# Table lookup of the weights by row copies and two matmuls, with the third query and key part on GpSimd

## The chip, the cores and the metric

The kernel runs on one core of a Trainium2 chip. The metric is the device time of one launch in microseconds (us), the median of three runs. The core has TensorE (PE; its weight loads are shown as PEld), VectorE (DVE), ScalarE (ACT), GpSimd (POOL) and SyncE (SP), which here only issues transfers. Each engine works through its own instructions in order, and engines wait for each other on semaphores.

## What is computed

A transformer of six sublayers runs over 4096 tokens of 256 features: a mixture of experts, an attention with biases, the mixture again, a feed-forward layer whose weights are looked up, a second attention, and the looked-up layer again. The change lies in the projection of the first attention, which also looks up the weights for the later layers:

```python
# first attention: layernorm, then
q = x @ Wq.T + bq;  k = x @ Wk.T + bk;  v = x @ Wv.T + bv      # 4096 x 256, 16 heads
# looked-up layer: 16 table entries, three index matrices of 688 x 256
gate_w = lut[gate_idx];  up_w = lut[up_idx];  down_w = lut[down_idx]
```

The kernel keeps float32 accuracy. A float32 number is split into three bfloat16 parts (first, rest, rest of the rest) for queries and keys, and also for the table entries, so that matmuls with 0/1 operands reproduce them.

## The kernel before

The function `project_phase` runs twice, once per attention. Only its first run (`lookup` and `combine` set) is touched; the second run has neither lookup nor combination.

**Tiles.** The 4096 tokens are `TILES` = 8 tiles of 512. For a tile t, DVE first completes its rows: `combine_rows` adds four expert outputs to each token (`add_pair`, L113, eight instructions for each of two pairs), `find_moments` takes mean and variance (L558 to L565). POOL turns these into scale and shift (`rstd_of`, L340 to L345) and issues the gather transfers of the expert rows of a later tile (`gather`, L100). ACT normalises (L479). PE transposes the tile in two halves (`x_turn`, L377) into one PSUM bank; ACT copies each half out (`x_hi`, L485), and DVE takes what the copy left over (`x_lo`, L569), which frees the bank for the next half. PE then runs `project(t, m)` for m = 0 to 3 (two halves of q, two of k; six matmuls each, L368) and `values(t, half)` for two halves.

**Parts.** For every m, ACT writes the first part (`first`, L454), DVE the rest (`take_first`, L578), ACT the second part (`second`, L465), DVE the third (`third`, L585). SP stores the three parts of each m to DRAM (L318). ACT copies the values out (`copy_values`, L470).

**Lookup.** The three index matrices lie side by side as 128 partitions x 4608 columns: six chunks of 768, which SP loads (`load_idx`, L271 to L280) and ACT turns into bfloat16 (`read_idx`, L489), read as `PIECES` = 9 pieces of 512 columns. For a piece, DVE makes 16 masks, one per table entry (`masks`, L595: index equal to k), in a ring of eight. PE multiplies each mask by three diagonal matrices (`diag`, entry k times the identity, one per part): 48 matmuls of 128x512 into one PSUM bank (`look_up`, L411). ACT copies the sum out (`copy_found`, L495), and SP stores it (L284). Pieces 0 and 1 are done before the first tile; piece t+2 is done in tile t, a quarter at a time, for t = 0 to 6.

**Order.** The order on each engine is written out by hand. In tile t PE does the four projections, both halves of the values, two quarters of the lookup, `x_turn(t+1, 0)`, a quarter, `x_turn(t+1, 1)`, a quarter. ACT does `normalise(t+1)` first, then first and second parts, `x_hi(t+1, 0)` among them, the values, `x_hi(t+1, 1)`, `copy_found(t+2)`. DVE does the combination of tile t+1 with eight masks between its pairs, the moments, then rests and thirds with the other masks, `x_lo(t+1, 0)` and `x_lo(t+1, 1)` between them. POOL clears the padding of the value tile (`pads`, two memsets, L359 and L361) behind its last tile. At tile 7 SP also starts loading the first heads' queries and keys (`load_stack`). A block ends when all engines and all stores are done; the heads phase follows.

## Time and profile before

| | us |
|---|---|
| median of 3 runs | 2749.64 (2746.08 to 2749.93) |
| the profiled execution, its own time | 2749.25 |
| its span in the profile | 2747.5 |
| the touched phase (first projection, with the lookup) | from 457.4 to 680.5 of the span |
| start of `project(0, 0)`, of `project(7, 0)`, first matmul of the heads | 496.1, 663.8, 680.5 |

Busy time over the whole span: PE 88%, DVE 72%, ACT 54%, POOL 34%. How to read the views: a row of the order of time gives the start, the duration, engine, line, operation, output<-input and shape, xN for N like instructions merged, and in square brackets how long the engine had been idle before and what released it. A row of a stretch gives its length, then busy us (and number) of PE, PEld, DVE, ACT and POOL, the granted TensorE clock as a share of 2.4 GHz, the busy share of the DMA engines and GB/s. Idle time of an engine that isn't the bound costs nothing.

### The profile page before, as it was taken

The numbers are of one execution on the slowest core, as the hardware profiler recorded it, in microseconds if no ns is written. First come the engines' busy times: TensorE is split into PE (matmuls) and PEld (weight loads), VectorE is DVE, ScalarE is ACT, GpSimd is POOL, SyncE is SP. The second block draws the span as 40 slices with busy tenths as digits, with TensorE's granted clock in tenths as the row PEclk, the third lists the DMA queues.
The fourth block names the chain that finished last, engine by engine and source line by source line (L and its number), as shares of the span: only waits on it lengthen the run. The fifth ranks groups of instructions, "written<-read, shape, count | busy, mean of one in ns | idle before, by whom it ended". The sixth has DMA issues, their size and how long they took to land. (4 is left out here: it accounts for less than half of the span.)

```text
span 2747.5 us, 50426 instructions
## 1 busy us (share of the span) xinstructions
PE 2430.6 (88%) x15174; PEld 1583.9 (58%) x15190; DVE 1973.1 (72%) x5616; ACT 1474.8 (54%) x3654; POOL 939.3 (34%) x1304
## 2 busy tenths in 40 slices
PE   6996997898999999959969967996889999996998
PEld 4776995565233333547759956775633333345776
DVE  5885887776888887658858856764678888864544
ACT  3443663343578787624436633343637877773343
POOL 4774664112232232237746641110122232220000
PEclk8998998999799999979989988998879999998999
DMA  4546555565435455355465552322544455434010
GB/s 144 178 168 178 185 184 185 199 219 164 93 77 116 93 111 111 95 166 175 169 171 186 185 201 105 101 92 81 169 96 101 99 102 119 95 81 150 31 39 23
DMA packets 256413, 359.75 MB, mean 131 GB/s; under 512 B 43494, under 2 KB 205591, under 8 KB 250007
## 3 DMA queue, kind: packets, MB, share of 16 engines
q1 hardware_dynamic: 220822, 249.53, 34.9%
q0 software_dynamic: 35328, 106.99, 10.5%
q8 instruction: 132, 2.16, 0.4%
q14 instruction: 131, 1.07, 0.1%
HBM read 199.16 MB, written 156.47 MB: 129 GB/s over the span
## 5 line engine op out<-in xcount | busy, mean ns | idle before, releaser
L1299 DVE CUSTOM_DVE_ANT_0 attn_heads_masked_s<-attn_heads_s_ps,attn_heads_causal 128x768 bf16<-128x768 f32 (+7 forms) x1024 | 726.6, 754 | 137.2 <-PE attn_heads_s_ps L1101 121.6
L1218 ACT ACTIVATE attn_heads_probs<-attn_heads_st_ps 128x512 f32<-128x512 f32 (+3 forms) x1536 | 663.4, 494 | 227.5 <-PE attn_heads_st_ps L1120 213.6
L2123 POOL DMA_INDIRECT y_dram<-moe_expert_y_sb,moe_expert_rows_y x288 | 277.0, 962 | 187.9 <-ACT moe_expert_rows_y L2211 131.9
L1136 PE MATMUL attn_heads_o_ps<-attn_heads_probs,attn_v_sb 128*32 128x512 f32 (+3 forms) x3072 | 328.6, 500 | 0.6 <-POOL attn_heads_probs L1043 0.4
L1616 POOL DMA_INDIRECT xs_dram<-moe_route_xn,rows_at x256 | 263.9, 1031 | 96.9 <-issue 75.0
L1043 POOL TENSOR_SCALAR_AFFINE_SELECT attn_heads_probs<-attn_heads_probs 128x512 f32<-128x512 f32 x256 | 163.5, 638 | 360.3 <-ACT attn_heads_probs L1218 355.0
L1120 PE MATMUL attn_heads_st_ps<-attn_heads_more_st 99*128 99x512 bf16 x960 | 261.2, 329 | 0.1
L1101 PE MATMUL attn_heads_s_ps<-attn_heads_more_st 96*128 96x512 bf16 (+1 forms) x960 | 245.9, 334 | 8.0 <-DVE attn_heads_row_max L1299 4.3
L1120 PEld LDWEIGHTS attn_heads_st_ps<-attn_heads_more_st 99*128 99x128 bf16 x960 | 84.4, 97 | 212.2 <-ACT attn_heads_probs L1218 158.4
L2151 PE MATMUL moe_expert_gu_ps<-moe_w_hi,moe_expert_xT_hi 128*128 x576 | 189.0, 328 | 1.7 <-DVE moe_expert_xT_lo L2234 1.7
L2193 ACT ACTIVATE moe_expert_xT_hi<-moe_expert_xT_ps 128x256 fp32r<-128x256 f32 x288 | 110.9, 385 | 131.4 <-PE moe_expert_xT_ps L2137 130.4
L1101 PE MATMUL attn_heads_s_ps<-attn_stack 96*128 96x512 bf16 (+2 forms) x576 | 156.9, 357 | 26.9 <-DVE attn_heads_row_max L1299 11.2
L2151 PE MATMUL moe_expert_gu_ps<-moe_w_hi,moe_expert_xT_lo 128*128 x576 | 163.9, 285 | 0.0
L2151 PE MATMUL moe_expert_gu_ps<-moe_w_lo,moe_expert_xT_hi 128*128 x576 | 163.7, 284 | 0.0
L2511 ACT ACTIVATE lut_gate<-lut_g_ps 128x512 f32<-128x512 f32 x96 | 57.3, 597 | 192.9 <-PE lut_g_ps L2422 192.9
L1120 PE MATMUL attn_heads_st_ps<-attn_stack 99*128 99x512 bf16 (+3 forms) x576 | 159.5, 335 | 0.9 <-ACT attn_heads_probs L1218 0.7
L2234 DVE TENSOR_TENSOR moe_expert_xT_lo<-moe_expert_xT_ps,moe_expert_xT_hi 128x256 fp32r<-128x256 f32 x288 | 122.2, 424 | 50.4 <-ACT moe_expert_xT_hi L2193 46.4
L2589 DVE SCALAR_TENSOR_TENSOR lut_hid<-lut_gate,lut_u_ps 128x512 f32<-128x512 f32 x80 | 54.9, 686 | 134.5 <-PE lut_u_ps L2422 131.4
L2137 PE MATMUL moe_expert_xT_ps<-ident,moe_expert_x_sb 128*128 128x128 f32 x576 | 113.4, 280 | 37.7 <-DMA moe_expert_x_sb<-xs_dram 35.7
L1136 PEld LDWEIGHTS attn_heads_o_ps<-attn_heads_probs,attn_v_sb 128*32 128x32 f32 x3072 | 60.7, 108 | 123.0 <-issue 59.3
L2399 POOL TENSOR_TENSOR lut_var_eps<-lut_moments,eps 128x4 f32<-128x4 f32 x16 | 3.2, 198 | 372.7 <-DVE lut_moments L2570 372.7
L2241 DVE TENSOR_TENSOR moe_expert_hid<-moe_expert_gate,moe_expert_gu_ps 128x128 f32<-128x128 f32 x288 | 83.1, 289 | 64.9 <-ACT moe_expert_gate L2199 60.3
(277 smaller groups left out, 6097.6 us busy)
## 6 DMA issues: line engine op xcount, KB each, us to landing
moe_expert_x_sb<-xs_dram SPq DMA_DIRECT2D x288, 136.0 KB
attn_stack<-y_dram POOLq DMA_DIRECT2D x32, 512.0 KB, 5.5
o_dram<-attn_heads_oT SPq DMA_DIRECT2D x64, 256.0 KB, 3.7
lut_y_sb<-y_dram POOLq DMA_DIRECT2D x32, 512.0 KB, 5.8
moe_route_w_raw<-in_L_ffn_we_dram SPq DMA_DIRECT2D x96, 128.0 KB, 3.7
q_dram<-attn_proj_parts SPq DMA_DIRECT2D x32, 384.0 KB, 4.1
k_dram<-attn_proj_parts SPq DMA_DIRECT2D x32, 384.0 KB, 3.1
x_mid<-moe_route_x_sb SPq DMA_DIRECT2D x16, 512.0 KB, 2.9
```

Of the source, the lines that this page charges most:

```text
L1043: pool.affine_select(out=d, in_=d, compare_op=ALU.is_ge, fill=0.0, base=0, pattern=[[0, QUAD], [1, P]], channel_multiplier=-1).then_inc(ma ...
L1101: last = pe.matmul(s_ps[:, at + a // TILE, 0:w], q_st(r)[0:DEPTH, h, i * P:(i + 1) * P], k_st(r)[0:DEPTH, h, a:a + w], start=True, stop=True)
L1120: pe.matmul(st_ps[:, v % NB, 0:w], k_st(n % R)[0:ROWS, h, j * P:(j + 1) * P], q_st(n % R)[0:ROWS, h, first:first + w], start=True, stop=Tr ...
L1136: last = pe.matmul(o_ps[h * VW:(h + 1) * VW, use % OB, TILE - w:TILE], v_sb[:, at:at + VW], probs[:, G % NR, h, 0:w], start=(j == 0), stop ...
L1218: act.activation(probs[:, G % NR, h, 0:w], st_ps[:, v % NB, 0:w], ACT.Exp, scale=scale)\
L1299: dve.tensor_tensor_reduce(out=masked_s[:, use % 4, 0:w], in0=s_banks[:, at * TILE:at * TILE + w], in1=causal[:, SEQ - w:SEQ], scale=1.0, ...
L1616: pool.indirect_dma_start(xs_dram, bass.IndirectOffsetOnAxis(rows_at[:, n * SUB + s, k:k + 1], 0), xn[:, n % RX, s, :], None).then_inc(sca ...
L2123: pool.indirect_dma_start(y_dram, bass.IndirectOffsetOnAxis(rows_y[:, s % RI:s % RI + 1], 0), y_sb[:, s % AHEAD, :], None)\
L2137: last = pe.transpose(xT_ps[:, s % 2, kd * P:(kd + 1) * P], x_sb[:, s % AHEAD, kd * P:(kd + 1) * P], ident[:, :])
L2151: last = pe.matmul(gu_ps[:, s % 2, 0:D], a, b, start=(n == 0), stop=(n == len(pairs) - 1))
L2193: act.activation(xT_hi[:, s % RH, :, :].rearrange("p k t -> p (k t)"), xT_ps[:, s % 2, 0:D], ACT.Copy).then_inc(xh_ready, 1)
L2234: dve.tensor_tensor(xT_lo[:, s % RH, :, :].rearrange("p k t -> p (k t)"), xT_ps[:, s % 2, 0:D], xT_hi[:, s % RH, :, :].rearrange("p k t -> ...
```

## The change

In the first projection:

1. Each chunk of indices is stored to DRAM as bfloat16 and loaded back so that the four groups of 32 rows of a piece lie side by side, copied to each of four groups of 32 partitions (`store_idx`, `load_copies`). Partition group b tests the entries 4a+b: a unit (a quarter of a piece, 32 rows) takes four masks, so a piece still takes 16.
2. `pick` sums, for the 32 rows of a unit, all three parts of the found entry: four matmuls into 96 partitions of a new bank `p_ps`. ACT copies them out as bfloat16 (`copy_picked`), and one matmul with `join` adds the three parts and puts the rows in place in `w_ps`. A piece takes 16 + 4 matmuls in place of 48, and 4 + 1 ACT copies in place of 1.
3. The bank for `p_ps` is taken from the values: `v_ps` has one half-tile buffer, not two.
4. `third` moves from DVE to POOL; the `rest` ring has four buffers, not two.
5. The orders change: ACT does `normalise(t+1)` behind the values and `second(t, 1)`; before the first tile it does all index chunks and four units' copies ahead of `normalise(0)`; POOL clears the padding in tile 2.
6. The setup builds small `pick` and `join` matrices instead of `diag`.

```diff
-    TB = 1 if lookup else 2
+    TB, VB = (1, 1) if lookup else (2, 2)
+    RR = 4 if lookup else 2
...
-        v_ps = ps("v_ps", [P, 2, 2, D])
+        v_ps = ps("v_ps", [P, VB, 2, D])
...
+                def store_idx(c):
+                    sp.wait_ge(idx_ready, c + 1)
+                    sp.dma_start(idx_dram[:, c * 3 * D:(c + 1) * 3 * D], idx_b[:, c % 2, :]).then_inc(idx_stored[c % 2], 16)
+
+                def load_copies(piece):
+                    if piece >= PIECES:
+                        return
+                    chunks = -(-(piece + 1) * TILE // (3 * D))
+                    for r in range(2):
+                        if len(range(r, chunks, 2)):
+                            sp.wait_ge(idx_stored[r], 16 * len(range(r, chunks, 2)))
+                    if piece >= RC:
+                        sp.wait_ge(mask_ready, LUT * (piece - RC + 1))
+                    rows = idx_dram[:, piece * TILE:(piece + 1) * TILE].rearrange("(q r) c -> r q c", r=ROWS)
+                    for b in range(SETS):
+                        sp.dma_start(copies[b * ROWS:(b + 1) * ROWS, piece % RC, :, :], rows).then_inc(copies_loaded[piece % RC], 16)
...
+                    load_idx(1)
...
                     load_idx(CHUNKS - 1)
-                    for c in range(1, CHUNKS - 1):
+                    store_idx(0)
+                    load_copies(0)
+                    load_idx(2)
+                    store_idx(1)
+                    load_copies(1)
+                    for c in range(3, CHUNKS - 1):
                         load_idx(c)
+                        store_idx(c - 1)
+                    for c in range(CHUNKS - 2, CHUNKS):
+                        store_idx(c)
...
+                        if lookup and m == 0:
+                            load_copies(t + 2)
...
+                def third(t, m):
+                    pool.wait_ge(second_ready, 4 * t + m + 1)
+                    pool.tensor_tensor(parts[:, t % 2, m, part_at(2, m), :], rest[:, m % RR, :], parts[:, t % 2, m, part_at(1, m), :], ALU.subtract)\
+                        .then_inc(parts_ready, 1)
...
+                    pool.memset(join[:, :, :], 0.0).then_inc(join_zeroed, 1)
+                    rstd_of(0)
+                    for s in range(SUB):
+                        gather(SUB + s)
+                    for t in range(TILES):
+                        third(t, 0)
+                        if t + 1 < TILES:
+                            rstd_of(t + 1)
+                        third(t, 1)
+                        if t + 2 < TILES:
+                            for s in range(SUB):
+                                gather((t + 2) * SUB + s)
+                        third(t, 2)
+                        third(t, 3)
+                        if t == 2:
+                            make_pads()
...
+                    use = 2 * t + half
+                    if use >= VB:
+                        pe.wait_ge(v_ready, use - VB + 1)
...
+                def join_up(u):
+                    piece, q = divmod(u, SETS)
+                    pe.wait_ge(picked_ready, u + 1)
+                    if q == 0 and piece:
+                        pe.wait_ge(found_ready, piece)
+                    pe.matmul(w_ps[:, :], join[0:FOUND, q, :], picked[0:FOUND, u % 2, :], start=(q == 0), stop=(q == SETS - 1))\
+                      .then_inc(joined, 1)
+
+                def look_up(u):
+                    if u:
+                        join_up(u - 1)
+                    if u < UNITS:
+                        for a in range(HIGH):
+                            n = u * HIGH + a
+                            pe.wait_ge(mask_ready, n + 1)
+                            pe.matmul(p_ps[0:FOUND, :], pick[:, a, :, :].rearrange("p l r -> p (l r)"), mask[:, n % NM, :],
+                                      start=(a == 0), stop=(a == HIGH - 1)).then_inc(mask_used, 1)
...
                 if lookup:
-                    pe.wait_ge(diag_ready, LUT // 4)
-                    for quarter in range(4):
-                        look_up(0, quarter)
-                    for quarter in range(3):
-                        look_up(1, quarter)
+                    pe.wait_ge(pick_ready, 2)
+                    for u in range(SETS + 2):
+                        look_up(u)
                 x_turn(0, 0)
                 if lookup:
-                    look_up(1, 3)
+                    look_up(SETS + 2)
                 x_turn(0, 1)
+                if lookup:
+                    look_up(SETS + 3)
...
+                    act.wait_ge(idx_loaded[idx_slot(c)], 48 if c == CHUNKS - 1 else 48 * (c // (RI - 1) + 1))
+                    if c >= 2:
+                        act.wait_ge(idx_stored[c % 2], 16 * (c // 2))
+                    act.activation(idx_b[:, c % 2, :], idx_int[:, idx_slot(c), :], ACT.Copy).then_inc(idx_ready, 1)
+
+                def copy_picked(u):
+                    if u and u % SETS == 0:
+                        copy_found(u // SETS - 1)
+                    if u < UNITS:
+                        act.wait_ge(mask_used, HIGH * (u + 1))
+                        if u >= 2:
+                            act.wait_ge(joined, u - 1)
+                        act.activation(picked[0:FOUND, u % 2, :], p_ps[0:FOUND, :], ACT.Copy).then_inc(picked_ready, 1)
+
+                def some_picked(t, quarter):
+                    if lookup and (t + 2) * SETS + quarter <= UNITS:
+                        copy_picked((t + 2) * SETS + quarter)
...
+                    for c in range(2, CHUNKS):
+                        read_idx(c)
+                    for u in range(SETS):
+                        copy_picked(u)
                 normalise(0)
+                if lookup:
+                    for u in range(SETS, SETS + 2):
+                        copy_picked(u)
                 x_hi(0, 0)
+                if lookup:
+                    copy_picked(SETS + 2)
                 x_hi(0, 1)
                 if lookup:
-                    copy_found(1)
-                    for c in range(3, CHUNKS):
-                        read_idx(c)
+                    copy_picked(SETS + 3)
...
+                    if combine:
+                        first(t, 0)
+                        first(t, 1)
+                        second(t, 0)
+                        first(t, 2)
+                        copy_values(t, 0)
+                        first(t, 3)
+                        copy_values(t, 1)
+                        second(t, 1)
+                        if t + 1 < TILES:
+                            normalise(t + 1)
+                        some_picked(t, 0)
+                        second(t, 2)
+                        some_picked(t, 1)
+                        second(t, 3)
+                        if t + 1 < TILES:
+                            x_hi(t + 1, 0)
+                            some_picked(t, 2)
+                            x_hi(t + 1, 1)
+                            some_picked(t, 3)
+                        continue
...
+                def masks(u):
+                    piece, q = divmod(u, SETS)
+                    if q == 0:
+                        dve.wait_ge(copies_loaded[piece % RC], 16 * SETS * (piece // RC + 1))
+                    for a in range(HIGH):
+                        n = u * HIGH + a
                         if n >= NM:
                             dve.wait_ge(mask_used, n - NM + 1)
-                        dve.tensor_scalar(mask[:, n % NM, :], idx_b[:, piece * TILE:(piece + 1) * TILE], float(k), None, ALU.is_equal)\
+                        dve.tensor_scalar(mask[:, n % NM, :], copies[:, piece % RC, q, :], entry[:, a:a + 1], None, ALU.is_equal)\
...
+                    masks(0)
+                    masks(1)
                 if combine:
                     combine_rows(0, 0)
                 if lookup:
-                    masks(1, 0)
-                    masks(1, 1)
+                    masks(2)
+                    masks(3)
                 if combine:
                     combine_rows(0, 1)
                     find_moments(0)
                 if lookup:
-                    masks(1, 2)
-                    masks(1, 3)
-                if biased:
-                    dve.memset(ones[:, :].bitcast(F32), 1.0)
-                    dve.wait_ge(bv_hi_ready, 1)
-                    dve.tensor_tensor(bv_parts[:, 1, :], bv_row[:, :], bv_parts[:, 0, :].bitcast(F32), ALU.subtract)\
-                       .then_inc(bv_ready, 1)
+                    for q in range(SETS):
+                        masks(SETS + q)
...
+                    if combine:
+                        if t + 1 < TILES:
+                            combine_rows(t + 1, 0)
+                        take_first(t, 0)
+                        if t + 1 < TILES:
+                            combine_rows(t + 1, 1)
+                            find_moments(t + 1)
+                        take_first(t, 1)
                         some_masks(t, 0)
+                        take_first(t, 2)
                         some_masks(t, 1)
-                        combine_rows(t + 1, 1)
-                        find_moments(t + 1)
+                        take_first(t, 3)
+                        some_masks(t, 2)
+                        if t + 1 < TILES:
+                            x_lo(t + 1, 0)
+                        some_masks(t, 3)
+                        if t + 1 < TILES:
+                            x_lo(t + 1, 1)
+                        continue
```

## Rows read from the trace of the kernel before

**Rows 1.** Busy time by stretch: one plain tile, from project to project.
```profile
543.88:567.40 23.52, 21.90 (x113) 14.35 (x113) 18.22 (x52) 9.57 (x19) 3.61 (x7) 1.00 0.60 213
```

**Rows 2.** Order of time, PE: lookups and a gap in tile 1, tile 7.
```profile
531.49 5.13 PE L411 MATMUL attn_proj_w_ps<-attn_proj_mask,attn_proj_diag 128*128 128x512 bf16 x23 [0.16 <-issue]
538.44 2.76 PE L411 MATMUL attn_proj_w_ps<-attn_proj_mask,attn_proj_diag 128*128 128x512 bf16 x12 [1.39 <-DVE attn_proj_mask L595]
541.04 0.60 PE L377 MATMUL attn_proj_t_ps<-ident,attn_proj_xn 128*128 128x128 f32 x4
...
663.78 0.58 PE L368 MATMUL attn_proj_qk_ps<-attn_proj_xT_hi,attn_proj_w_hi 128*128 128x512 f32 x1
...
669.44 0.28 PE L368 MATMUL attn_proj_v_ps<-attn_proj_w_hi,attn_proj_xT_hi 128*128 128x256 f32 x1
```

**Rows 3.** Order of time, ACT: tile 1, and the values of tile 7.
```profile
531.05 2.08 ACT L479 ACTIVATE attn_proj_xn<-attn_proj_x_sb,attn_proj_shift,attn_proj_rstd 128x256 f32<-128x256 f32 x4 [9.69 <-POOL attn_proj_shift L345]
534.52 0.63 ACT L465 ACTIVATE attn_proj_parts<-attn_proj_rest 128x512 bf16<-128x512 f32 x1 [0.24 <-DVE attn_proj_rest L578]
544.27 0.60 ACT L495 ACTIVATE attn_proj_found<-attn_proj_w_ps 128x512 f32<-128x512 f32 x1 [1.99 <-PE attn_proj_w_ps L411]
...
674.76 0.66 ACT L470 ACTIVATE attn_v_sb<-attn_proj_v_ps 128x256 f32<-128x256 f32 x2 [2.00 <-PE attn_proj_v_ps L368]
```

**Rows 4.** Order of time, DVE: before the first project, and in tile 1.
```profile
495.29 0.69 DVE L569 TENSOR_TENSOR attn_proj_xT_lo<-attn_proj_t_ps,attn_proj_xT_hi 128x512 fp32r<-128x512 f32 x1 [2.34 <-ACT attn_proj_xT_hi L485]
...
519.41 3.25 DVE L113 SCALAR_TENSOR_TENSOR attn_proj_x_sb<-attn_stack,cw_at,attn_proj_x_sb 128x256 f32<-128x256 f32 x8
...
538.10 1.70 DVE L595 TENSOR_SCALAR attn_proj_mask<-attn_proj_idx_b 128x512 bf16<-128x512 bf16 x8
```

**Rows 5.** Order of time before the first tile: SP, ACT and DVE.
```profile
471.46 0.47 SPq L280 DMA_DIRECT2D attn_proj_idx_int<-in_L_ffn_down_idx_dram  x1
472.95 0.47 SPq L273 DMA_DIRECT2D attn_proj_idx_int<-in_L_ffn_down_idx_dram  x1
476.10 0.84 ACT L489 ACTIVATE attn_proj_idx_b<-attn_proj_idx_int 128x768 bf16<-128x768 int32 x1 [2.68 <-DMA attn_proj_idx_int<-in_L_ffn_down_idx_dram]
485.00 1.41 DVE L558 BATCH_NORM_STATS2 attn_proj_stats<-attn_proj_x_sb 128x6 f32<-128x256 f32 x4
488.81 2.07 ACT L479 ACTIVATE attn_proj_xn<-attn_proj_x_sb,attn_proj_shift,attn_proj_rstd 128x256 f32<-128x256 f32 x4 [6.04 <-POOL attn_proj_shift L345]
```

**Rows 6.** A gap on PE in the second projection, and two stretches with their clock.
```profile
1937.60 0.77 PE L377 MATMUL attn_proj_t_ps<-ident,attn_proj_xn 128*128 128x128 f32 x4 [2.21 <-ACT attn_proj_xn L479]
...
1938.00:1941.00 3.00, 3.00 (x11) 2.31 (x10) 2.31 (x4) 2.20 (x6) 0.00 (x0) 0.50 0.00 0
681.00:714.00 33.00, 25.56 (x67) 5.24 (x66) 29.25 (x83) 2.94 (x5) 12.96 (x12) 0.50 0.63 109
```

**Rows 7.** Masks at 655 to 658 (min/median/max ns), POOL operations, one gather (us to landing).
```profile
L595 DVE TENSOR_SCALAR attn_proj_mask<-attn_proj_idx_b x8: 273/278/964, 655.6 to 657.7; 128x512 bf16<-128x512 bf16 x8
655.48 0.98 POOL L361 MEMSET attn_v_sb<- 128x512 f32 x1
648.49 6.93 POOL L359 MEMSET attn_v_sb<- 128x8192 f32 x1
L1066 POOL TENSOR_TENSOR attn_v_sb<-attn_v_sb,attn_heads_inv_all x24: 1272/1278/1296, 877.2 to 2455.7; 128x512 f32<-128x512 f32 x24
attn_stack<-y_dram POOLq DMA_DIRECT2D x32, 512.0 KB, 5.5
```

**Rows 8.** Costliest groups by line: the rest with a pointer operand, and without.
```profile
L578 DVE SCALAR_TENSOR_TENSOR attn_proj_rest<-attn_proj_qk_ps,attn_proj_b_col,attn_proj_parts 128x512 f32<-128x512 f32 x32 | 23.4, 748 | 34.9 <-ACT attn_proj_parts L454 33.3
L581 DVE TENSOR_TENSOR attn_proj_rest<-attn_proj_qk_ps,attn_proj_parts 128x512 f32<-128x512 f32 x32 | 21.4, 687 | 37.1 <-ACT attn_proj_parts L455 36.9
```

**Rows 9.** Order of time at the phase's end: the last key stores, the first matmul behind.
```profile
671.92 1.15 SPq L318 DMA_DIRECT2D k_dram<-attn_proj_parts  x2
680.55 1.33 PE L1101 MATMUL attn_heads_s_ps<-attn_stack 96*128 96x512 bf16 x4 [5.83 <-PEq L252]
```

179 lines of the change are left out of this document (91 added, 88 removed).

## The prediction, made before the changed kernel was run

> **What bounds the kernel now.** Only the first projection with its lookup changes, 457.4 to 680.5 us of the span, so I read that stretch: first busy time by stretch, then the order of time of each engine. A plain tile takes 23.52 us from project to project, and PE is busy for 21.90 of them at full clock, DVE for 18.22, ACT for 9.57, POOL for 3.61 [rows 1]. PE is the bound, and its one gap of 1.39 us waits for masks [rows 2]. The reader is to see that 48 lookup matmuls at 5.13/23 = 0.22 us each [rows 2] are 10.7 us of the tile. ACT stands idle for 9.69 us ahead of `normalise` [rows 3] and costs nothing there. Three times therefore make up the phase: the stretch before the first project, which starts behind the last `x_lo` at 495.29 + 0.69 = 496.0 [rows 4]; seven intervals to project(7, 0) at 663.78, 167.8 us [rows 2]; and 16.8 us from there to the first matmul of the heads at 680.55 [rows 9].
>
> **What is taken off the engines.** PE loses 28 of 48 matmuls a tile: 6.2 us. DVE loses four thirds of 0.69 us (their shape is that of the rest without a pointer [rows 8]). ACT gains four copies of 0.60 us [rows 3]. The masks keep their number, but their entry is now a pointer operand. A rest with a pointer takes 748 ns, one without 687 [rows 8]; so a mask should go from 1.70/8 = 0.21 us [rows 4] to 0.27, 1.0 us a tile. The other end, a mask that loses its fast form altogether, is 0.69 + 0.06 = 0.75. I take 0.27: the rows show only the small addition. By busy time alone a tile would fall to PE's 21.9 - 6.2 = 15.7 or DVE's 18.2 - 2.8 + 1.0 = 16.4. I don't forecast that, because the new order makes one chain through PE, ACT and DVE.
>
> **The chain of a tile, after.** From the start of project(t, 0), each step waiting for the one before:
> - four projections 669.44 - 663.78 = 5.66 [rows 2];
> - first half of the values (674.76 - 669.44)/2 = 2.66 [rows 2, 3]; as there is one bank now, PE waits for its copy, 0.66 + 0.04 [rows 3]; second half 2.66; its copy 0.70. Sum 12.3;
> - `second(t, 1)` 0.57 (0.63 less the overlap of neighbours), then `normalise(t+1)`, which now stands here, 2.0 [rows 3]. Sum 14.9;
> - `copy_found` 0.51 and the copy of the first unit 0.60 [rows 3]; PE's join and four picks 5 x 0.22 + 0.2 = 1.3. Sum 17.3. (The first unit's picks are done by 14, also if their masks wait for the new copies: SP issues those behind third(t, 0), at about 7, and a round trip is 3.15 [rows 5].)
> - the second unit's copy and `second(t, 3)` 1.1, `x_hi(t+1, 0)` 0.60 [rows 3], `x_lo` 0.73 [rows 4], transposes 0.64 [rows 2], `x_hi(t+1, 1)` 0.64, `x_lo` 0.73; hops 0.3. Sum 22.0.
>
> So 22.0 us in place of 23.5, although PE has lost 6.2: seven intervals 154.0, which is 13.8 less than 167.8. Beside the chain: the combination to the scale took 531.05 - 519.41 = 11.6 with eight masks in it [rows 3, 4]; without masks, with two rests (1.4) and a wait of at most one third on POOL (1.28 [rows 7]) it is 12.6, and `normalise` asks for it at 12.9. It is hidden by 0.3; more delay would count in full. The gathers stand behind third(t, 1) on POOL now, issued at 14 to 16; they land 5.5 later [rows 7], at 21.5, just as the next pairs need them: 0 to 2 us a tile, taken as 0 since take_first has 2 us of slack on ACT. Stores of m = 1 to 3 stand behind four more issues on SP, but their thirds come later than those.
>
> **The clock.** At 1937.60 PE had idled 2.21 us, and from 1938 to 1941 the granted clock was 0.50, 1.2 GHz [rows 6]. The chain above gives PE a gap of that size in every tile: 2.1 us from the first unit's picks to its copy, behind `normalise`. I take 3 us at the lower level in each tile, as there. They hold the join and four picks of two units: 1.1 us longer on the chain for one, 0.5 for the other, most of which hides behind ACT. Tile 23.6, seven intervals 165.4: 2.4 less than before. That leaves nearly nothing of the gain.
>
> **Before the first tile.** ACT now reads all six chunks before the first copy, and SP works them off in round trips. SP's chunk-5 loads end at 471.9 [rows 5], three issues of 0.47 later now: store 0 at 473.4. A load is seen 476.10 - 472.95 = 3.15 after its issue [rows 5], and I take that for a store too. Store 0 is in DRAM at 476.5; seven issues at 0.48; store 1 issues at 479.9, is in at 483.0; seven issues; chunk 3 lands at 489.1; its read 0.84 [rows 5]; store 3, for which chunk 5's buffer waits, in at 493.1; last read 493.9. Only then comes copy 0. Four units of copy, join and picks: 0.60 + 1.35 each; DVE's masks of unit 3 wait for unit 1, and behind them stand a pair (3.2) and 488.81 - 485.00 = 3.8 [rows 5] to the scale: `normalise(0)` at 504.0, done at 506.0; 1.1 for two copies; 4.9 for two units' join and picks (1.3 each), the transposes' halves and their copies beside and behind them: project(0, 0) at 512.0, 16 later than 496.0. Nothing hides this. The clock adds to it. PE starts this stretch from long idleness, and in a stretch of that kind, 681 to 714, it was busy for 25.56 of 33 us and stayed at 0.50 [rows 6]; picks and copies in turn keep it busy for 2.35 of 3.0, the same share. At that level the five matmuls take 1.1 longer per unit, 4 us on the way to project, and the first tile's 24 matmuls at 0.227 more cost 3.5 of their 5.4 until the clock rises: 16 + 7.5 = 23.5. Bounds 16 to 23.5; I take the upper, as the row nearest to it shows it. Setup on DVE is shorter and stays hidden.
>
> **After the last tile.** From project(7, 0): second(7, 1) ends at 12.9; three thirds of 1.28 on POOL (an operation of this shape took 1278 ns there [rows 7]) end at 16.8; issue 0.5; then 3.15 and 1 us to the heads: 21.4 against 16.8, +4.6. Before, 7.5 us passed from the last key store's issue, 673.07, to 680.55 [rows 9], so +8 is the other end; I take +4.6, as the stack's loads are issued earlier here in relation to the stores.
>
> **Sum.** 23.5 - 2.4 + 4.6 = +25.7 on the profiled execution's 2749.25 (which is within 0.4 of the median 2749.64): 2775 us.
>
> **A rule against it.** POOL clears the padding in tile 2, just when DVE should make unit 19's masks. In the trace a mask took 964 ns, against 278, beside the memset of 0.98 us at 655.48 [rows 7]: it waited it out. The Trainium skill ("SBUF — State Buffer", "Who interferes with whom") says that a DVE operation that uses both its ports and a GpSimd operation exclude each other for the whole instruction; this trace's mask agrees, and by the rule all four masks would wait for the long memset.
>
> **Rivals.**
> - The memset wins: third(2, 3) ends within 0.2 us of the time at which the masks start, both one ACT step behind second(2, 3). Then PE, ACT and DVE wait for the rest of 6.93 us [rows 7]: 2775 + 7 = 2782. For it: the rest of the masks waits even if the first gets through. Against it: a later third. Chance 0.25.
> - The clock stays at 2.4 GHz: 16 - 13.8 + 4.6 = +6.8, 2756; for it: the plain tile kept 1.00 over a gap of 1.39 [rows 1, 2]. Chance 0.22, 0.10 of it under the bound below.
> - The masks lose their fast form: 16 x 0.48 = 7.7 us more DVE a tile than now; DVE becomes the bound with 16.4 + 7.7 = 24.1 a tile, 29.2 if it also waits out every third; at the latter seven times 5.6 more: 2814. Chance 0.08.
> - The chain doesn't hold because ACT's copies run beside PE's projections, and busy time decides: seven tiles of 16.5 are 52 less; 16 - 52 + 4.6 = -31, 2718. It ends faster from a tile under (167.8 - 20.6)/7 = 21.0 us. Against it: `x_turn` stands behind the second unit in PE's order, and that behind `normalise` in ACT's. Chance 0.07.
> - The forecast: 0.38.
>
> **How the numbers follow.** About 0.2% (5.5 us) is what can be told from no change. Slower: 0.38 + 0.25 + 0.12 + 0.08 = 0.83; same 0.10; faster 0.07. The range takes in the full-clock case, less 3 for shorter round trips, and the memset case, plus 8 for the tail's and the gathers' upper ends: 2753 to 2790; it leaves out the last two rivals.
>
> **What would show it.** Project(0, 0) at 512 to 516 with ACT reading indices until 494; thirds of about 1.28 on POOL; masks of 0.35; a PE gap of 2 us behind `normalise` in every tile, with the clock at 0.50 after it; project to project 22 to 24; in tile 2 masks of 7 us or not; heads some 21 us after project(7, 0). Wrong would be: first project before 505, or tiles under 21.

## The result, and the profile after

The changed kernel takes 2778.75 us (median of 4 runs, 2776.94 to 2781.25), the kernel before beside it 2749.78: a ratio of 1.0111, 95% interval 1.0099 to 1.0124. It is slower by 29 us; 2775 was predicted, with 2753 to 2790 as the range. The profiled execution took 2776.94 us, its span 2775.1.

The columns of a stretch are its length, then busy us (and number) of PE, PEld, DVE, ACT and POOL, the granted clock, the DMA share and GB/s. First comes the stretch up to project(0, 0), then tiles 0, 1, 2, 4 and 5, then the tail:

```profile
455.20:511.00 55.80, 18.05 (x47) 7.48 (x48) 26.25 (x97) 15.57 (x24) 6.59 (x12) 0.52 0.68 210
511.00:536.60 25.60, 19.15 (x84) 12.66 (x84) 16.51 (x48) 12.29 (x24) 11.30 (x11) 0.87 0.60 185
536.60:562.06 25.46, 21.66 (x85) 14.04 (x85) 17.64 (x48) 11.61 (x23) 10.64 (x11) 0.73 0.66 203
562.06:594.49 32.43, 20.19 (x85) 12.84 (x85) 24.97 (x48) 11.99 (x23) 18.36 (x13) 0.84 0.64 206
619.50:644.90 25.40, 19.66 (x85) 12.79 (x85) 17.52 (x48) 11.97 (x24) 10.51 (x11) 0.87 0.75 242
644.90:668.70 23.80, 20.89 (x85) 13.31 (x85) 18.29 (x48) 11.97 (x24) 10.72 (x11) 0.78 0.57 174
693.07:713.22 20.15, 11.26 (x58) 8.88 (x59) 3.00 (x4) 6.81 (x14) 4.58 (x5) 0.84 0.86 207
```

Beside [rows 1] PE has lost work in a tile (19.2 us in tile 0, 21.7 in tile 1, about half of which ran at 1.2 GHz, against 21.9), and yet the plain tiles take 23.8 to 25.6 us in place of 23.5, and tile 2 even 32.4. The granted clock, 1.00 before, is 0.73 to 0.87. No engine is full: the tile is a chain.

To compare kernels I count from the end of PE's last matmul of the expert phase (450.11 before, 447.96 after): the front up to project(0, 0), the seven intervals to project(7, 0), and the tail to the first matmul of the heads.

| us | front | seven intervals | tail | sum | rest of the span |
|---|---|---|---|---|---|
| before | 46.0 | 167.7 | 16.8 | 230.4 | 2517.1 |
| after | 63.1 | 182.1 | 20.2 | 265.3 | 2509.9 |
| difference | +17.0 | +14.4 | +3.4 | +34.8 | -7.2 |

The rest of the span has the same instructions in every kernel here, and lay between 2509.3 and 2525.2 in the fourteen profiled executions; its -7.2 is within that scatter, and I don't count it to the change. I therefore read edits of 5 to 10 us in the touched stretch of the trace, and give the whole times with their intervals.

**The front** (order of time, PE and ACT). The first picks are done at 481.5, but ACT copies them at 490.45, behind the last index reads. Then every unit takes 3.0 us, and `normalise(0)` starts at 500.75:

```profile
479.55 1.91 PE L495 MATMUL attn_proj_p_ps<-attn_proj_mask,attn_proj_pick 128*96 128x512 bf16 x4 [31.59 <-DVE attn_proj_mask L709]
...
480.12 0.84 ACT L574 ACTIVATE attn_proj_idx_b<-attn_proj_idx_int 128x768 bf16<-128x768 int32 x1 [5.62 <-DMA attn_proj_idx_int<-in_L_ffn_down_idx_dram]
...
488.76 1.78 ACT L574 ACTIVATE attn_proj_idx_b<-attn_proj_idx_int 128x768 bf16<-128x768 int32 x2 [1.03 <-DMA attn_proj_idx_int<-in_L_ffn_down_idx_dram]
...
490.45 0.57 ACT L583 ACTIVATE attn_proj_picked<-attn_proj_p_ps 96x512 bf16<-96x512 f32 x1
...
491.08 0.61 PE L485 MATMUL attn_proj_w_ps<-attn_proj_picked,attn_proj_join 96*128 96x512 bf16 x1 [9.62 <-ACT attn_proj_picked L583]
...
493.44 0.59 ACT L583 ACTIVATE attn_proj_picked<-attn_proj_p_ps 96x512 bf16<-96x512 f32 x1 [2.41 <-PE attn_proj_p_ps L495]
...
500.75 2.07 ACT L562 ACTIVATE attn_proj_xn<-attn_proj_x_sb,attn_proj_shift,attn_proj_rstd 128x256 f32<-128x256 f32 x4 [0.72 <-POOL attn_proj_shift L394]
```

**A plain tile** (tile 1, from 536.61; order of time, DVE, POOL, SP and PE). Third(1, 0) starts on POOL at 541.12 and lasts 3.45 us, to the end of DVE's eight combination instructions and 1.0 more. Only then SP stores, loads rows of a later tile, and issues the index copies, 9.0 to 11.1 us into the tile. The first masks come 15.1 us into it, PE waits, and the first unit's picks are done at 17.6 (16.2 to 18.1 in the seven tiles):

```profile
540.30 3.25 DVE L113 SCALAR_TENSOR_TENSOR attn_proj_x_sb<-attn_stack,cw_at,attn_proj_x_sb 128x256 f32<-128x256 f32 x8
...
541.12 3.45 POOL L401 TENSOR_TENSOR attn_proj_parts<-attn_proj_rest,attn_proj_parts 128x512 bf16<-128x512 f32 x1 [6.67 <-ACT attn_proj_parts L548]
...
544.60 0.36 SPq L365 DMA_DIRECT2D q_dram<-attn_proj_parts  x1
...
545.06 0.43 SPq L282 DMA_DIRECT2D attn_proj_x_sb<-x_mid  x1
...
545.60 2.10 SPq L318 DMA_DIRECT2D attn_proj_copies<-idx_dram  x4
...
551.74 1.28 DVE L709 TENSOR_SCALAR attn_proj_mask<-attn_proj_copies,attn_proj_entry 128x512 bf16<-128x512 bf16 x4 [5.42 <-DMA attn_proj_copies<-idx_dram]
...
552.29 1.94 PE L495 MATMUL attn_proj_p_ps<-attn_proj_mask,attn_proj_pick 128*96 128x512 bf16 x4 [2.11 <-DVE attn_proj_mask L709]
```

**Tile 2** (order of time). The row of unit 19's first mask begins at 585.16, while third(2, 3) is still on POOL (584.11 to 585.27), and the memset follows that without a gap. The mask waits out both: 7.12 us for it, 8.68 for four in place of 1.13, and PE waits 6.09:

```profile
585.16 8.68 DVE L709 TENSOR_SCALAR attn_proj_mask<-attn_proj_copies,attn_proj_entry 128x512 bf16<-128x512 bf16 x4
...
585.21 6.93 POOL L406 MEMSET attn_v_sb<- 128x8192 f32 x1
...
592.33 0.66 PE L495 MATMUL attn_proj_p_ps<-attn_proj_mask,attn_proj_pick 128*96 128x512 bf16 x1 [6.09 <-DVE attn_proj_mask L709]
```

**The tail** (order of time). ACT makes the second parts of m = 1 to 3 behind the copies of the values, so the last key stores go out at 708.33 to 709.80, 3.4 us ahead of the heads; before, they went out by 673.07 and 7.5 us passed [rows 9]:

```profile
704.79 0.66 ACT L553 ACTIVATE attn_v_sb<-attn_proj_v_ps 128x256 f32<-128x256 f32 x2 [2.25 <-PE attn_proj_v_ps L443]
...
706.33 1.16 ACT L548 ACTIVATE attn_proj_parts<-attn_proj_rest 128x512 bf16<-128x512 f32 x2
...
708.33 1.47 SPq L365 DMA_DIRECT2D k_dram<-attn_proj_parts  x2
...
713.22 1.22 PE L1240 MATMUL attn_heads_s_ps<-attn_stack 96*128 96x512 bf16 x3 [8.14 <-PEq L273]
```

### The profile page after: what moved, and what is told of

Same layout as the page of the kernel before. It is cut to its first block and busy times, and to the rows that moved or that the text cites. A ratio compares the mean times of both kernels' runs of the same rounds, so it can differ in the third digit from the quotient of the medians.

```text
span 2775.1 us, 50095 instructions
## 1 busy us (share of the span) xinstructions
PE 2407.5 (87%) x14938; PEld 1569.6 (57%) x14938; DVE 1972.6 (71%) x5606; ACT 1496.0 (54%) x3690; POOL 990.6 (36%) x1337
## 5 line engine op out<-in xcount | busy, mean ns | idle before, releaser
L2276 PE MATMUL moe_expert_xT_ps<-ident,moe_expert_x_sb 128*128 128x128 f32 x576 | 113.5, 279 | 38.8 <-DMA moe_expert_x_sb<-xs_dram 36.2
```

Source lines behind the costliest of these rows:

```text
L2276: last = pe.transpose(xT_ps[:, s % 2, kd * P:(kd + 1) * P], x_sb[:, s % AHEAD, kd * P:(kd + 1) * P], ident[:, :])
```

## The experiments

All differ from the changed kernel, or from `e7_order`, by the edit shown. Ratios are to the kernel before, on the same chip. Where the code is the same, the front still differs by up to 0.8 us from kernel to kernel (62.3 to 63.1), and the intervals of the kernels from `e7_order` on by 3.0 (142.9 to 145.9).

| kernel | front | seven intervals | tail | sum | ratio (95% interval) |
|---|---|---|---|---|---|
| after | 63.1 | 182.1 | 20.2 | 265.3 | 1.0111 (1.0099 to 1.0124) |
| e1_pads | 62.8 | 175.8 | 21.6 | 260.2 | 1.0115 (1.0090 to 1.0140) |
| e2_copies | 62.8 | 169.7 | 20.1 | 252.6 | 1.0069 (1.0048 to 1.0090) |
| e3_front | 55.7 | 181.9 | 20.1 | 257.8 | 1.0110 (1.0080 to 1.0139) |
| e4_fill | 62.5 | 176.3 | 20.1 | 258.9 | 1.0094 (1.0072 to 1.0117) |
| e5_third | 62.3 | 182.1 | 19.6 | 264.0 | 1.0115 (1.0090 to 1.0140) |
| e6_three | 55.2 | 162.1 | 20.1 | 237.5 | 1.0033 (1.0016 to 1.0050) |
| e7_order | 55.4 | 145.9 | 20.2 | 221.5 | 0.9947 (0.9929 to 0.9965) |
| e8_tail | 55.4 | 145.2 | 18.2 | 218.8 | 0.9971 (0.9957 to 0.9985) |
| e9_warm | 54.1 | 142.9 | 20.1 | 217.1 | 0.9957 (0.9940 to 0.9974) |
| e10_early | 57.6 | 143.1 | 20.2 | 220.9 | 0.9963 (0.9949 to 0.9977) |
| e11_third7 | 55.7 | 144.9 | 19.7 | 220.2 | 0.9975 (0.9964 to 0.9986) |
| e12_best | 53.9 | 145.7 | 18.4 | 218.0 | 0.9956 (0.9938 to 0.9973) |

### The memset

```diff
+                    make_pads()
                     rstd_of(0)
...
-                        if t == 2:
-                            make_pads()
```

> The changed kernel with the two padding memsets on GpSimd moved from tile 2 to ahead of the first scale, where no masks are made; nothing else differs. Theory (the memset blocked the masks of tile 2 and all else waited): project(2,0) to project(3,0) falls from 32.4 us to the 24.9 of the other tiles, nothing at the front moves since ScalarE reads indices until 490.5 anyway: -7.4 us, 2771. Rival (the masks of tile 2 were late for their copies all the same, so the memset only filled a wait): -3 us or less, and tile 2 stays above 28. Second rival: the memset of 6.9 us now holds up VectorE's setup at the front: tile 2 gains 7 and project(0,0) comes up to 7 later, 0 in all.

Tile 2 and tile 3 of this kernel, by stretch:

```profile
562.88:588.84 25.96, 21.29 (x85) 13.80 (x85) 16.61 (x48) 12.03 (x24) 11.35 (x11) 0.74 0.67 218
...
588.84:613.99 25.15, 19.77 (x85) 12.82 (x85) 16.59 (x48) 11.94 (x24) 11.30 (x11) 0.86 0.67 215
```

Tile 2 takes 25.96 us, 6.5 less, and is like its neighbours; the front is 0.3 shorter. The theory holds, nearly at its size. The tail of this run is 1.5 longer, with part of its values at the lower clock (0.75 from 692 to 701), so the sum fell by 5.1, which the whole time doesn't show. The wait itself was no chance of one run: in all four kernels with the memset in tile 2 and the thirds on POOL (after, `e2_copies`, `e3_front`, `e4_fill`) the first mask of the tile's last unit stands for 7.12 to 7.14 us, and in `e5_third` one stands for 4.85 us until the same memset has ended.

### The index copies

```diff
                 for t in range(TILES):
+                    if lookup:
+                        load_copies(t + 2)
                     if combine:
                         x_complete(sp, t)
...
-                        if lookup and m == 0:
-                            load_copies(t + 2)
```

> The changed kernel with the loads of the next index copies issued by SyncE at the start of each tile, ahead of the stores, not behind the store of the first part set (which waits for GpSimd's third). Theory (the masks of the first unit wait for copies that are issued 9 us into the tile in place of the 7 that I had taken): TensorE's gap ahead of the first picks, 4.1 us in tile 0, falls to about 2, the granted clock is low for less than 9.7 us per tile, and a plain tile takes 23.6 in place of 24.9: -1.3 x 7 = -9 us, 2770. Rival (the chain through ScalarE decides, the gap only moves behind it): tiles within 0.3 of 24.9, -2 us or less.

Tile 5 by stretch, and its copies, first masks and PE's longest gap in the order of time:

```profile
636.26:658.48 22.22, 18.23 (x85) 12.49 (x85) 16.45 (x47) 11.50 (x23) 11.62 (x11) 0.92 0.69 217
```

```profile
634.59 2.33 SPq L318 DMA_DIRECT2D attn_proj_copies<-idx_dram  x4
...
645.89 1.13 DVE L709 TENSOR_SCALAR attn_proj_mask<-attn_proj_copies,attn_proj_entry 128x512 bf16<-128x512 bf16 x4
...
652.12 0.39 PE L485 MATMUL attn_proj_w_ps<-attn_proj_picked,attn_proj_join 96*128 96x512 bf16 x1 [3.00 <-ACT attn_proj_picked L583]
```

The copies go out 1.7 us ahead of the tile, the masks stand 9.6 us into it and wait for nothing, and the tile takes 22.22 us; the clock is at 0.92. The first unit's picks are done 12.9 us into this tile, and 12.9 or 14.2 into the others. Seven intervals lose 12.4 us, where 9 were expected. What is left is PE's 3.00 us behind `normalise`, the gap of the predicted chain (2.1 there). This is the largest single cause in the tiles.

### The front

```diff
-                    for c in range(2, CHUNKS):
-                        read_idx(c)
-                    for u in range(SETS):
-                        copy_picked(u)
+                    read_idx(2)
+                    copy_picked(0)
+                    copy_picked(1)
+                    read_idx(3)
+                    copy_picked(2)
+                    copy_picked(3)
```

Reads and stores of chunks 4 and 5 go into tiles 0 and 1, behind `normalise` and the store of m = 1.

> The changed kernel with ScalarE copying the first four units between the index reads: read 2, units 0 and 1, read 3, units 2 and 3, normalise; chunks 4 and 5 are read and stored in tiles 0 and 1. Theory (the front is a chain of round trips on SyncE and ScalarE that now stands ahead of the first copy, which started at 490.5 although the first picks were done by 481.5): normalise(0) starts about 8 us earlier, at 493, project(0,0) at about 503 in place of 511, and all of it is kept: -8 us, 2771. Rival (the gathers and VectorE's combination of tile 0 would set normalise(0) anyway): project(0,0) within 2 us of 511 after the start is allowed for, -2 us. Second rival: the later reads and stores of chunks 4 and 5 cost tiles 0 and 1 what the front gains.

ACT in the order of time:

```profile
481.37 0.59 ACT L583 ACTIVATE attn_proj_picked<-attn_proj_p_ps 96x512 bf16<-96x512 f32 x1 [0.33 <-PE attn_proj_p_ps L495]
...
486.69 0.84 ACT L574 ACTIVATE attn_proj_idx_b<-attn_proj_idx_int 128x768 bf16<-128x768 int32 x1 [1.73 <-DMA attn_proj_idx_int<-in_L_ffn_down_idx_dram]
...
490.42 0.59 ACT L583 ACTIVATE attn_proj_picked<-attn_proj_p_ps 96x512 bf16<-96x512 f32 x1 [2.40 <-PE attn_proj_p_ps L495]
...
493.33 2.07 ACT L562 ACTIVATE attn_proj_xn<-attn_proj_x_sb,attn_proj_shift,attn_proj_rstd 128x256 f32<-128x256 f32 x4 [2.32 <-POOL attn_proj_shift L394]
```

The first copy stands at 481.37 in place of 490.45, `normalise(0)` at 493.33 in place of 500.75; the front is 7.3 us shorter, and the intervals lose nothing to the later reads (181.9 against 182.1). The theory holds. The whole time, 1.0110, has an interval too wide to show it.

### TensorE kept busy in the gap

```diff
+                        if u >= 2 * SETS and u % SETS == 0:
+                            for _ in range(16):
+                                pe.matmul(p_ps[0:FOUND, 0:HIGH * FOUND], pick[:, 0, :, :].rearrange("p l r -> p (l r)"),
+                                          pick[:, :, :, :].rearrange("p a l r -> p (a l r)"), start=True, stop=True)
                         for a in range(HIGH):
```

> The changed kernel with 16 more matmuls of 384 columns (of constants, their sums are overwritten) on TensorE ahead of the first picks of every tile, which then wait for masks: 16 x 0.17 = 2.7 us at 2.4 GHz, put into the gap. They compute nothing that is used. Theory (the clock that falls behind the gap costs the tile): the granted clock of a tile rises from 0.8 to above 0.9, and the tile from project to project falls by 1 to 2 us although TensorE has 2.7 us more to do: -7 to -14 us, 2765 to 2772. Rival (masks and ScalarE's copies set the pace, and the clock only fills waits): the tile stays within 0.3 us, or grows by what stands out of the gap, up to 0.6: 0 to +4 us, 2779 to 2783.

Tiles 4 and 5 by stretch:

```profile
619.69:644.72 25.03, 22.46 (x100) 15.60 (x100) 16.59 (x48) 12.00 (x24) 10.61 (x11) 0.86 0.64 204
644.72:667.25 22.53, 19.76 (x101) 13.69 (x101) 17.04 (x48) 12.03 (x24) 10.52 (x11) 1.00 0.64 200
```

With 16 matmuls more, tiles 5 and 6 run wholly at 2.4 GHz and take 22.5 and 22.0 us, 1.3 and 2.4 less than in the changed kernel; the plain ones among the others stay at 0.84 to 0.86 and at 25.0 to 26.0 (in tile 4 the values ran at 1.2 GHz already, the 16 took 4.42 us and reached 2 us past the first masks). The intervals lose 5.8 us. So PE's own work isn't the bound, and part of the late copies' price comes through the clock. In tiles 5 and 6 it was 1.3 and 2.4 us: in the changed kernel too SP has no rows to load ahead of the copies there, and the copies go out 8.5 us into these tiles in both. How much it was in the others, where the clock stayed low, this run doesn't settle.

### The thirds on VectorE again

These lines are on VectorE; the four calls on GpSimd go.

```diff
                             combine_rows(t + 1, 1)
+                        third(t, 0)
...
                         some_masks(t, 2)
+                        third(t, 1)
+                        third(t, 2)
                         if t + 1 < TILES:
                             x_lo(t + 1, 0)
                         some_masks(t, 3)
+                        third(t, 3)
```

> The changed kernel with the thirds back on VectorE (third(t,0) behind the combination's second pair, the others between masks and the leftovers of the transposes); gathers on GpSimd follow the scale. Theory (a third on GpSimd waits until VectorE's train of combination instructions is over, 3.4 us in place of 1.15, and the last ones make the tail longer): the tail falls from 20.1 to about 16.8 (-3.4), the index copies go out 0.5 earlier in each tile (-3.5 in seven), the phase is 7 shorter; the memset in tile 2 still costs its 7. Rival (moving the thirds was right, VectorE now delays the leftovers of the transposes by 0.7 to 1.4 a tile): tail -3.4, tiles +5 to +10, the phase +2 to +7.

Third(6, 0) and the first masks of tile 6 (from 667.01), DVE in the order of time:

```profile
673.88 0.68 DVE L694 TENSOR_TENSOR attn_proj_parts<-attn_proj_rest,attn_proj_parts 128x512 bf16<-128x512 f32 x1
...
679.97 1.14 DVE L705 TENSOR_SCALAR attn_proj_mask<-attn_proj_copies,attn_proj_entry 128x512 bf16<-128x512 bf16 x4 [2.82 <-DMA attn_proj_copies<-idx_dram]
```

Neither theory holds in size. Third(6, 0) now ends 7.6 us into the tile, not 8.0, and the masks wait for the copies all the same, 13.0 into it; the intervals are equal and the tail 0.5 shorter. Moving the thirds costs and gains nothing here that stands out of the scatter, and isn't why the tail is long.

### The three together

The diffs of `e1_pads`, `e2_copies` and `e3_front`.

> Three edits together: memsets at the front, index copies at the tile's start, ScalarE's first units between the index reads. One at a time the stretch from the end of the phase before to the heads (265.3 with the change, 230.4 before) fell to 260.2, 252.6 and 257.8: -5.1, -12.7, -7.5. Theory (three separate places that share no wait): they add up, -25, the stretch 240, tile 2 like the others at about 23; about +10 on the kernel before, 1.0035. Rival (the tiles then meet the same chain through ScalarE, whose granted clock the memset's pause had helped or hurt): -18 or less, 247 and above.

The sum fell by 27.8 us, to 237.5, more than the 25.3 of the three alone, and the ratio is 1.0033 as forecast. That fits three places that share no wait. Without late copies and memset the intervals are 5.5 us shorter than those of the kernel before: the new lookup does pay there, and the front (+9.2) and the tail (+3.4) eat it.

### Another order

```diff
-                    for half in range(2):
-                        values(t, half)
+                    values(t, 0)
+                    if combine:
+                        some_lookup(t, 0)
+                    values(t, 1)
                     if not combine:
                         continue
-                    some_lookup(t, 0)
                     some_lookup(t, 1)
...
                         first(t, 3)
+                        some_picked(t, 0)
                         copy_values(t, 1)
...
                         take_first(t, 0)
+                        some_masks(t, 0)
                         if t + 1 < TILES:
                             combine_rows(t + 1, 1)
```

Beside this `some_picked(t, 1)` stands right behind `normalise`, SyncE calls `load_copies(t + 3)` at the tile's start (and `load_copies(2)` ahead of the tiles), and the four gathers stand ahead of third(t, 0).

> The three edits of the run before, and another order: TensorE picks the first unit between the two value halves, ScalarE copies it ahead of the second half, its masks are made ahead of the combination's second pair (index copies a tile earlier, gathers first on GpSimd). Theory (a tile is the chain values, normalise, units, transposes through one bank each, in which TensorE waits 0.75 for the values' bank and 3.0 behind normalise): both waits are filled, a tile falls from 22.5 to 19 to 20, the stretch to about 218, 12 less than before: 0.9955. Rival (VectorE's masks ahead of the scale delay normalise by as much, or low clock takes it): tiles above 22, stretch about 240.

Tile 5 by stretch, and PE and ACT in the order of time:

```profile
609.03:629.42 20.39, 18.10 (x85) 12.59 (x85) 18.00 (x48) 11.89 (x24) 9.25 (x11) 0.92 0.76 245
```

```profile
609.03 0.50 PE L444 MATMUL attn_proj_qk_ps<-attn_proj_xT_hi,attn_proj_w_hi 128*128 128x512 f32 x1 [0.17 <-DVE attn_proj_xT_lo L688]
...
618.90 0.60 ACT L585 ACTIVATE attn_proj_picked<-attn_proj_p_ps 96x512 bf16<-96x512 f32 x1
...
624.15 0.94 PE L453 MATMUL attn_proj_t_ps<-ident,attn_proj_xn 128*128 128x128 f32 x4 [2.04 <-ACT attn_proj_xn L564]
```

PE has one gap left, 2.04 us for `normalise`; the values' bank and the first unit's copy now wait under other work. Tiles 3 to 6 take 20.4 us, the intervals 145.9, and the kernel is faster than both, 0.9947. With the same lookup work as after, only placed otherwise, the intervals are 36.2 us shorter: in the tiles the order made the loss, not the arithmetic.

### The tail

```diff
+                    if combine and t == TILES - 1:
+                        first(t, 0)
...
+                        second(t, 2)
+                        second(t, 3)
+                        copy_values(t, 0)
```

> The reordered kernel of the run before (e7_order), with ScalarE making all second parts of the last tile ahead of the copies of its values. Theory (the tail is 20.1 in place of 16.8 because ScalarE's second parts stand behind the copies of the values, so the last store goes out at 16.8 and not at 9.3): the last stores go out 7 us earlier, the heads start as in the kernel before, 16.8 behind project(7,0): -3.4 us. Rival (in the kernel before the tail was the landing of the stack's loads, 8 to 10 us each, and this kernel would meet them too): tail 17.5 to 19, -1 to -2.5.

```profile
660.25 1.47 SPq L367 DMA_DIRECT2D k_dram<-attn_proj_parts  x2
...
670.17 1.22 PE L1259 MATMUL attn_heads_s_ps<-attn_stack 96*128 96x512 bf16 x3 [6.48 <-PEq L273]
```

The last key stores go out 8.2 to 9.7 us behind project(7, 0), as in the kernel before, and the heads start 8.4 us behind the last of them: tail 18.2, 2.0 less. In size the rival is the nearer one. What ends the phase is the landing of the stores, here and then in the changed kernel (KB, median us from issue to landing, of the phase's last store):

```profile
w_dram<-attn_proj_found SPq DMA_DIRECT2D x1, 256.0 KB, 7.9
```

```profile
w_dram<-attn_proj_found SPq DMA_DIRECT2D x1, 256.0 KB, 2.9
```

In both kernels the heads start 0.5 us behind that landing. The stack's loads have landed 13 us behind project(7, 0) in both; stores issued after that take 2.6 to 2.9 us, those issued here while the loads were under way 7.5 to 8.2. So most of what the earlier issue gains is lost in landing. The whole time, 0.9971, doesn't show the 2.0 us: `e7_order`, measured on another chip, has 0.9947.

### The clock at the front

```diff
                     for u in range(SETS + 2):
+                        warm({0: 48, SETS + 1: 12}.get(u, 4))
                         look_up(u)
```

`warm(n)` is n matmuls of `pick` with itself, 384 columns, into `t_ps`, which is still free.

> The reordered kernel (e7_order) with matmuls of constants on TensorE ahead of the first picks (48) and in the waits for the copies of the first units (4 each, 12 behind normalise), so that it doesn't stand idle; they compute nothing that is used. Theory (the first units run at half the clock, 3.0 us a unit in place of 1.95, four of them between normalise(0) and project(0,0)): granted clock 1.00 from the first pick, project(0,0) about 4 us earlier, -4 us. Rival (the copies and VectorE's scale set the pace): clock 1.00 and project(0,0) within 1 us. What I had charged for the clock at the front was 7.5 us.

480 to 494 by stretch, this kernel and then `e7_order`:

```profile
480.00:494.00 14.00, 9.91 (x48) 5.08 (x46) 11.27 (x34) 3.84 (x6) 0.00 (x0) 1.00 0.71 194
```

```profile
480.00:494.00 14.00, 10.86 (x24) 3.75 (x24) 13.83 (x48) 4.05 (x7) 1.69 (x4) 0.50 0.60 172
```

The clock is 1.00 in place of 0.50, a unit takes 1.93 us in place of 3.0, and the front is only 1.4 us shorter, nearly all behind `normalise(0)`, which stands 45.6 us into it (45.4 in `e7_order`). The rival holds: copies and DVE's scale set the pace.

### An earlier index store

```diff
+                if lookup:
+                    store_idx(0)
                 for t in range(1, RX):
                     load_x(t)
+                if lookup:
+                    load_copies(0)
+                    store_idx(1)
                 if biased:
...
                     load_idx(CHUNKS - 1)
-                    store_idx(0)
-                    load_copies(0)
+                    load_copies(1)
                     load_idx(2)
-                    store_idx(1)
-                    load_copies(1)
```

> The reordered kernel (e7_order) with the first index store and the first copies issued by SyncE right behind the weights' loads, ahead of later tiles' rows, biases and the last chunk. Theory (the store that waits in SyncE's queue from 464.3 to 471.6 sets the first masks at 479.4 and with them the whole front): first picks at about 474.5, project(0,0) 5 us earlier, -5 us. Rival (the transfers are bound by bandwidth there, or the biases and the later chunks come too late): within 2 us.

SP and DVE in the order of time:

```profile
469.06 0.34 SPq L305 DMA_DIRECT2D idx_dram<-attn_proj_idx_b  x1
...
475.38 1.75 SPq L318 DMA_DIRECT2D attn_proj_copies<-idx_dram  x4
...
483.20 0.41 DVE L759 TENSOR_TENSOR attn_proj_bv_parts<-attn_proj_bv_row,attn_proj_bv_parts 1x256 fp32r<-1x256 f32 x1 [4.46 <-ACT attn_proj_bv_parts L607]
...
483.55 2.17 DVE L717 TENSOR_SCALAR attn_proj_mask<-attn_proj_copies,attn_proj_entry 128x512 bf16<-128x512 bf16 x8
```

A miss. Counted from the expert phase's end the store goes out 6.4 us earlier than in `e7_order`, but its copies follow 6.3 us behind it in place of 3.6, while the loads of weights and rows are under way; and the biases now land late, so that DVE's split of them ends at 483.6 and holds the masks. First picks come no earlier, and the front is 2.2 us longer.

### The thirds, in the new order

The diff of `e5_third` on `e7_order`.

> The reordered kernel (e7_order) with the thirds on VectorE again. In the changed kernel that move made no difference (e5_third: seven intervals 182.1 against 182.1). Theory (it made none because the chain left VectorE 7 us of slack; now VectorE is busy for 18.0 of a tile of 20.4, and four thirds of 0.69 stand ahead of the scale and of the leftovers of the transposes): a tile grows by 0.5 to 1, +3 to +7 us on the stretch of 221.5. Rival (what VectorE loses to GpSimd's locks, 1.4 us a tile on masks, comes back): tiles within 0.2 of 20.4.

The group of masks (busy us, mean ns, idle before), here (three tiles) and in `e7_order` (two tiles):

```profile
L711 DVE TENSOR_SCALAR attn_proj_mask<-attn_proj_copies,attn_proj_entry 128x512 bf16<-128x512 bf16 x48 | 13.6, 346 | 0.0
```

```profile
L715 DVE TENSOR_SCALAR attn_proj_mask<-attn_proj_copies,attn_proj_entry 128x512 bf16<-128x512 bf16 x32 | 11.8, 429 | 0.0
```

The rival holds: tiles 3 to 6 take 20.3 to 20.4. Four thirds cost DVE 4 x 0.69 = 2.8 us a tile, but its 16 masks get 16 x 0.083 = 1.3 of that back, and the rest finds room. The whole times don't settle whether a few us are lost: 0.9975 here, 0.9956 to 0.9971 for the other kernels made from `e7_order` on the same chip.

### Both small edits

The diffs of `e8_tail` and `e9_warm` on `e7_order`.

> The reordered kernel with the last tile's order and the matmuls of constants at the front, together. One at a time they took 2.7 and 4.4 off the stretch of 221.5. If they add up it is 214.5 and the kernel is 16 below the one before, 0.994; if the difference in the tiles (3.0 of the 4.4) was the clock's scatter, 218 and 0.9955.

The sum is 218.0: front and tail add up (-1.5 and -1.8), and the 3.0 us in the tiles of `e9_warm` don't come again. Its ratio, 0.9956, can't be told from that of `e7_order`.

## Why the prediction was right, and where it wasn't

The sign and its main reason held: one chain through PE, ACT and DVE, and a front of round trips. That the sum came within 4 us of the result was luck: the front came out 6.5 us below its term and the tiles 16.8 above theirs, and the rest of the program happened to be 7.2 shorter in the profiled execution.

| term | predicted | trace | what the runs showed |
|---|---|---|---|
| front, with its clock | +23.5 | +17.0 | reads ahead of the copies 7.3, clock 1.4 |
| seven intervals | -2.4 | +14.4 | late copies 12.4, memset 6.5 |
| tail | +4.6 | +3.4 | ACT's order 2.0, thirds on POOL 0.5 |
| rest of the program | 0 | -7.2 | scatter |

- **The chain of a tile** was right: 22.0 us at full clock, and `e4_fill` ran tiles 5 and 6 at 1.00 in 22.5 and 22.0. With the clock 23.6 was told; without late copies and memset (`e6_three`) the seven took 22.2 to 24.8, 23.2 in the mean. Masks (0.34 us long, 0.26 apart) and the gathers (no combination waited) were as taken.
- **The step that failed** is "the first unit's picks are done by 14". I had SP issue the copies at 7 us and one round trip behind. In tile 1 they went out at 9.0 to 11.1, since third(t, 0) waits out DVE's train (2.3 us) and four issues take 2.1, masks stood at 15.1, and the picks were done at 17.6. It cost 12.4 us in seven tiles, which the sum had at zero. Part of it could be read beforehand: the eight combination instructions of 3.25 us [rows 4] lie where third(t, 0) would start, but no row showed a POOL operation waiting for such a train.
- **The clock in the tiles** was put at 3 us at the lower level; after shows (1 - 0.81) x 2 x 25 = 9.5, with the mean clock of its seven tiles. With the copies in time it is (1 - 0.92) x 2 x 22.2 = 3.6 in tile 5 of `e2_copies`, and (1 - 0.88) x 2 x 23.2 = 5.6 over the tiles of `e6_three`, so a good part of the excess was the copies' doing.
- **The memset** was a rival at 0.25, priced at 7 (2782), and happened: `e1_pads` measured 6.5. My ground against it, a later third, failed the other way: third(2, 3) itself held the first mask up until the memset was there. The mask waited for the whole memset, as it was priced there. Who comes first is a matter of 0.1 us, finer than the sum could tell, yet it came out the same way in four kernels; the safe place for such an instruction is where no masks run.
- **The front** without the clock came as told: `normalise(0)` 10.3 us behind the first copy (10.1 told). The clock's 7.5 was wrong: of the 3.5 in the first tile nothing came, as it ran at 1.00 to 525, and before it a run at 1.00 gained 1.4. Slower picks hid behind ACT's copies and DVE's combination. What is left of the front beyond `e3_front`, 9.7 us, lies ahead of the first picks: they start 31.6 us behind the last expert matmul, 18.5 before; that this is the index round trip through DRAM is argued from the rows and not shown, since the one run made for it, `e10_early`, didn't shorten it.
- **The tail** had nearly a right size for a wrong reason, which is luck: not three thirds of 1.28 on POOL, but ACT's second parts behind the values. Of the 3.4 us these explain 2.0, and the thirds 0.5. In `e8_tail` the last key store still lands 1.4 us later than in the kernel before, though it is issued only 0.4 later; no term had that.

The rivals: full clock (2756) fell, as the clock was low for over a third of the tiles' time; the masks kept their fast form; busy time didn't decide, though `e7_order` shows that another order gets nearer to it, 20.4 a tile with DVE at 18.0.

## What to carry to other kernels

When a change takes work off the bound engine, lay out the new order step by step and give every operand of a step its time of issue, with the queue it stands in: what is queued behind a store that waits for another engine arrives that much later. An order can be worth more than the arithmetic: here the same lookup was 1.1% slower in one order and 0.3 to 0.5% faster in others. What a slow clock costs depends on whether PE's work is on the chain: at the front 1.00 in place of 0.50 gained 1.4 us of 55, in tile 6 1.00 in place of 0.79 gained 2.4 of 24.

## What the hardware showed that I had not expected

- A third on POOL, 1.16 us (median of 32), took 3.44 to 3.45 in six tiles beside DVE's train of eight combination instructions of 0.4 to 0.5 us each: it got in between none of them. A mask on DVE in the same way waited out a third and the memset behind it. The Trainium skill ("SBUF — State Buffer", "Who interferes with whom") says that beside a DVE operation that uses both its ports the pair it shares with GpSimd goes to the one that issues first, for its whole instruction; in this trace the wait lasted for the whole train of instructions without a gap.
- Work moved to POOL comes back in part on DVE: with the thirds on POOL a mask took 429 ns in the mean, with the thirds on DVE 346. All twelve masks of over 0.45 us in `e7_order` began during a third on POOL and ended 0.15 us behind it.
- A store of 192 KB was followed by the load that waits for it after 3.6 us, and after 6.3 when it was issued among other loads.
